# A gated cross-attention block: the feed-forward in two token halves, each half's head placed among other work

## The diff under test

A feed-forward goes through all experts for tokens 0 to 447 and then through all experts for tokens 448 to 895. It has 16 stages of 4 units in place of 8 stages of 8, so each expert's weights are loaded twice. Everything between attention and experts (turning and dividing the outputs, projection, update of `x`, normalization, router, gates) is a set of small functions, `head(L)`, that work on one half. Those for half 1 are called at fixed chunks of the last two batches of attention, those for half 2 at fixed units of half 1. In layer 1 the two normalizations become one, with a scale worked out from the variance, and the router of half 1 finishes in the experts' block. Keys and values for layer 1 are made at fixed units of layer 0's loop. The weights `w2_sb`, the router's tiles and the gates have memory of their own, and the check of the next layer's mask comes after half 1's head. The expert loops are unrolled.

```diff
+            def rstd_of(pool, i):
+                ts = slice(4 * i, 4 * i + 4)
+                pool.wait_ge(s["moments_ready"], 4 * i + 4)
+                nc.gpsimd.tensor_scalar(scales[:, 0, ts], mv[:, ts, 1], EPS, None, ALU.add).then_inc(s["rstd_ready"], 1)
+                if L == 1:
+                    nc.gpsimd.tensor_scalar(scales[:, 1, ts], mv[:, ts, 1], 1.0 + EPS, EPS * EPS, ALU.mult, ALU.add)\
+                        .then_inc(s["rstd_ready"], 1)
...
+            HEAD_AT = CH * (B - 2) + 7
+            def pe_head(pe, k):
+                if k == 0:
+                    pe.wait_ge(s["ring_done"], RING_ALL)
+                    pe.wait_ge(s["outputs_copied"], B // 2)
+                    for t in range(2):
+                        hd["turn"](pe, t, bank[t])
+                if k == 1:
+                    pe.wait_ge(s["v_copied"], v_count(B))
+                    hd["turn"](pe, 2, aux)
+                if k == 2:
+                    pe.wait_ge(h["divided"], 4)
+                    hd["turn"](pe, 3, bank[0])
+                if L == 0 and k == 7:
+                    hd["norm_turn"](pe, 0, bank[1])
+                if L == 0 and k == 9:
+                    hd["logits"](pe, 0, aux)
+                if L == 0 and k == 13:
+                    hd["gates_turn"](pe, 0, bank[0])
+                if L == 1 and k == 4:
+                    pe.wait_ge(h["divided"], 12)
+                    hd["columns"](pe, 0, aux)
+                if L == 1 and k == 6:
+                    hd["project"](pe, 0, bank[1])
+                if L == 1 and k == 12:
+                    hd["norm_turn"](pe, 0, bank[0])
+                if L == 1 and k == 14:
+                    hd["logits"](pe, 0, aux)
...
+            U, STAGES = FC, 2 * E
+            UNITS, LAG = U * STAGES, 4
+            def pe_next(pe, n):
+                if n in (16, 17, 24):
...
+                    next_k(pe, 0, th, tall[(1, 0, 1)[th]])
+                if n in (34, 38, 39):
...
+                    next_v(pe, f, tall[(1, 3, 0)[f]])
+                if n in (42, 46, 47):
...
+                    next_k(pe, 1, th, tall[(1, 3, 0)[th]])
+            def dve_head(dve, n):
+                if n in (4, 5, 6, 8):
+                    t = 4 + (4, 5, 6, 8).index(n)
+                    hd["outputs"](dve, t, tall[(0, 1, 2, 0)[t - 4]])
+                if L == 0 and n == 9 or L == 1 and n == 15:
+                    hd["update"](dve, 1, tall[2])
...
+                if L == 0 and n == 22 or L == 1 and n == 27:
+                    hd["router_rest"](dve, 1)
...
+                    for m in range(2, STAGES):
+                        load(sp, m)
+                        if m == E - 1:
+                            hd["store_gates"](sp, 1)
+                        load_gates(sp, m)
+                        if L == 0 and m == 10:
+                            stack_next(sp, 0)
...
+                    if L == 0:
+                        stack_next(sp, 1)
...
+                    for n in range(LAG):
+                        hidden(pe, n)
+                    if L == 1:
+                        hd["gates_turn"](pe, 0, tall[0])
+                    hd["begin_y"](pe, 0)
+                    for n in range(UNITS):
+                        if n + LAG < UNITS:
+                            hidden(pe, n + LAG)
+                        back(pe, n)
+                        pe_head(pe, n)
+                        if L == 0:
+                            pe_next(pe, n)
+                    turn_y(pe, 1, tall[1])
```

More of the change, by code:

```diff
@@ L140, in build @@
         w1_sb = ffb[:, 4 * HALF:4 * HALF + 1024].rearrange("p (b f) -> p b f", b=2)
[L141 to L147, removed]
+        gate_b = e_flat[:, 0:2 * HALF].rearrange("p (b n) -> p b n", b=2)
+        y_t = e_flat[:, 2 * HALF:3 * HALF]
+        hg_sb = [u_all[:, k, 0:B // 2, :].rearrange("p b q -> p (b q)") for k in range(4)]
+        w2_sb = sb("w2_sb", [P, 2, FC, D])
+        lg = sb("lg", [TR, 8, T // 2, E])
+        ls = sb("ls", [TR, 8, T // 2])
+        g_h = sb("g_h", [E, HALF])
+        scales = sb("scales", [TR, 2, T])
         resid = ctx_sb[0:TR, 1, 0:T * D].rearrange("r (t d) -> r t d", t=T)
@@ L279, in attention @@
+        def attention(L, h, hd):
             s = {n: sem(f"a{L}_{n}") for n in (
@@ new lines, in act_head @@
+            def act_head(act, k):
+                if L == 0 and k == 8:
+                    hd["norm_copy"](act, 0, bank[1])
+                if L == 0 and k == 11:
+                    hd["router_exp"](act, 0)
+                if L == 0 and k == 14:
+                    hd["gates_copy"](act, 0, bank[0])
+                if L == 1 and k == 5:
+                    hd["columns_copy"](act, 0, aux)
+                if L == 1 and k == 13:
+                    hd["norm_copy"](act, 0, bank[0])
+                if L == 1 and k == 16:
+                    hd["router_exp"](act, 0)
@@ new lines, in dve_head @@
+            def dve_head(dve):
+                for t in range(4):
+                    hd["outputs"](dve, t, (bank[0], bank[1], aux, bank[0])[t])
+                if L == 0:
+                    dve.wait_ge(w_late, W_LATE)
+                    dve.wait_ge(tg_done, 1)
+                hd["update"](dve, 0, bank[1])
+                hd["moments"](dve, 0)
+                hd["apply"](dve, 0)
+                hd["router_first"](dve, 0, aux)
+                if L == 0:
+                    hd["router_rest"](dve, 0)
@@ L491, in pe_batch @@
                         max_scores(pe, *step, masked)
-                    if b == B - 1 and c >= TURN_AT and c - TURN_AT < T - 1:
-                        turn_outputs(pe, c - TURN_AT)
+                    pe_head(pe, CH * b + c - HEAD_AT)
             def finish_batches(pe):
                 weigh(pe, B - 1, CH - 1)
-                turn_outputs(pe, T - 1)
             def find_flag(pe):
@@ L831, in _ @@
                             sp.wait_ge(s[f"mask_in{par}{th}"], 32 * (B // 2 if L == 0 else 1))
+                    for m in range(2):
+                        for load in ("load_w1", "load_b1", "load_w2"):
+                            hd[load](sp, m)
                     if L == 0:
                         load_next_mask(sp)
+                        hd["store_gates"](sp, 0)
                 @block.gpsimd
@@ L1026, in _ @@
                         dve_batch(dve, b)
[L1027 to L1030, removed]
+                    dve_head(dve)
                     if L == 0:
[L1032 to L1049, removed]
+                        check_next_mask()
                 @block.tensor
@@ L1076, in _, with experts @@
                     pe_rounds(pe)
[L1077 to L1089, removed]
+        def experts(L, h, hd):
             s = {n: sem(f"f{L}_{n}") for n in (
[L1091 to L1094, removed]
+                "hidden_ready", "gelu_ready", "gated_ready", "y_added", "y_copied", "y_turned", "y_summed", "x_updated",
+                "out_stored", "gate_in0", "gate_in1")}
             s.update({n: sem(f"next_{n}") for n in ((
@@ L1098, in experts @@
             NEXT_KEYS = 2
[L1099 to L1113, removed]
@@ L1115, in early @@
-            def early(n, k):
-                return isinstance(n, int) and n < k
-            NEXT_AT, COPY_AT = (0, 1, 4), (5, 6, 7)
-            def is_expert(e, n):
-                return isinstance(e, int) and e == n
-            def load(sp, e, par):
-                if not early(e, 2):
-                    sp.wait_ge(s["hidden_ready"], U * (e - 1))
-                sp.dma_start(w1_sb[:, par, :], fw1[e]).then_inc(s[f"w1_in{par}"], 16)
-                if not early(e, 2):
-                    sp.wait_ge(s["gelu_ready"], U * (e - 1))
-                sp.dma_start(b1_sb[:, par, :], fb1[e]).then_inc(s[f"w1_in{par}"], 16)
-                if not early(e, 2):
-                    sp.wait_ge(s["y_added"], U * (e - 1))
-                sp.dma_start(w2_sb[:, par, :, :], fw2[e]).then_inc(s[f"w2_in{par}"], 16)
@@ L1154, in back @@
-            def back(pe, e, r, par, u, last):
-                n = U * e + u
-                if u == 0:
-                    pe.wait_ge(s[f"w2_in{par}"], 16 * r + 16)
-                pe.wait_ge(s["gated_ready"], n + 1)
-                fc, half = u // 2, u % 2
-                nc.tensor.matmul(wide[1][:, half, 0:HALF], w2_sb[:, par, fc, :], hg_sb[:, u % 4, :],
-                                 start=False, stop=last and fc == FC - 1, skip_group_check=True)\
-                    .then_inc(s["y_added"], 1)
@@ L1165, in pe_expert @@
-            def pe_expert(pe, e, r, par, first, last):
-                for u in range(U):
-                    if u + LAG < U:
-                        hidden(pe, e, r, par, u + LAG)
-                    elif not last:
-                        hidden(pe, e + 1, r + par, 1 - par, u + LAG - U)
-                    back(pe, e, r, par, u, last)
-                    if L == 0 and is_expert(e, 1) and u in NEXT_AT:
-                        th = NEXT_AT.index(u)
-                        if th == 0:
```

(267 more changed lines are left out.)

357 lines of the change are left out of this document (198 added, 159 removed).

## What the kernel has to compute

```python
x = x + tanh(g_xattn[0]) * attention0(layernorm(x), ctx)          # 16 heads of 8, softmax over 1500 keys
x = x + tanh(g_ffn[0])   * moe_top1(layernorm(x))                 # 8 experts, 128 -> 512 -> 128
x = x + tanh(g_xattn[1]) * attention1(layernorm(x), ctx) @ Wout.T
x = x + tanh(g_ffn[1])   * moe_top2(layernorm(x))                 # norms once more inside, with gamma, beta; residual

# the feed-forward, all experts on all tokens
for ei in range(8):
    h = gelu(xn @ W1[ei] + b1[ei])
    y = h @ W2[ei] + b2[ei]
    out = out + y * gate[:, ei, None]      # gate is 0 where the router did not choose ei
```

## Baseline

| what | us |
|---|---|
| median of 3 runs | 1101.99 (1097.48 to 1102.79) |
| the profiled execution, its own time | 1098.52 |
| its span in the trace | 1096.7 |
| TensorE (PE) busy in the span | 958.5 (87%) |
| VectorE (DVE) busy | 644.1 (59%) |
| ScalarE (ACT) busy | 598.0 (55%) |
| mean granted clock of TensorE | 0.93 of full speed |

### One profiled run, no edit

The page is one execution under the profiler, slowest core; times in us unless marked ns, Lnnn a source line. Parts: engine busy times, 40 slices in busy tenths (PEclk is TensorE's granted clock), DMA queues, the critical chain, the costliest instruction groups (busy, mean ns, idle before and its releaser), DMA issues. The chain is left out here.

```text
span 1096.7 us, 36329 instructions
## 1 busy us (share of the span) xinstructions
PE 958.5 (87%) x15724; PEld 608.7 (56%) x15724; DVE 644.1 (59%) x893; ACT 598.0 (55%) x862; POOL 376.1 (34%) x513
## 2 busy tenths in 40 slices
PE   4269999999999986799955899999999998729997
PEld 3135666666666655555532466666666665624553
DVE  5756666666666665344436666666666666263443
ACT  5255666666666664454421566666666666404443
POOL 5545545554455400330000554455445540010000
PEclk8577999999999998899985999999999999958999
DMA  9885766666656522642604366456645640012221
GB/s 221 193 239 141 196 169 182 173 184 185 185 162 198 151 62 78 159 110 81 147 9 125 104 159 154 128 126 165 149 134 131 161 124 17 4 38 71 82 72 43
DMA packets 116883, 142.94 MB, mean 130 GB/s; under 512 B 20129, under 2 KB 104906, under 8 KB 116275
## 3 DMA queue, kind: packets, MB, share of 16 engines
q1 hardware_dynamic: 114754, 139.83, 48.0%
q10 hardware_dynamic: 1344, 0.58, 0.3%
q0 software_dynamic: 624, 0.17, 0.2%
HBM read 62.93 MB, written 0.67 MB: 58 GB/s over the span
## 5 line engine op out<-in xcount | busy, mean ns | idle before, releaser
L612 DVE TENSOR_REDUCE mx<-ring 120x2 f32<-120x1000 f32 x372 | 446.3, 1200 | 240.2 <-PE ring L384 240.2
L592 ACT ACTIVATE e_sb<-wide 128x896 f32<-128x896 f32 (+1 forms) x384 | 352.2, 918 | 236.1 <-PE wide L418 204.9
L441 PE MATMUL bank<-e_sb,v_sb 128*32 128x168 f32 (+1 forms) x3072 | 191.5, 321 | 3.3 <-ACT e_sb L592 2.3
L384 PE MATMUL ring<-shared,q_all 64*56 64x500 bf16 x1488 | 153.9, 403 | 30.7 <-DVE mx L612 20.1
L418 PEld LDWEIGHTS wide<-q_all,shared 64*128 64x128 bf16 x6144 | 109.4, 95 | 88.5 <-issue 78.3
L418 PE MATMUL wide<-q_all,shared 64*128 64x56 bf16 x6144 | 152.0, 187 | 4.6 <-DMA q_all<-shift_sb 4.2
L1201 DVE TENSOR_TENSOR u_all<-ffb,e_sb 128x448 f32<-128x448 f32 x128 | 81.9, 646 | 122.6 <-PE wide L1161 102.2
L342 PE MATMUL bank<-ctx_sb,w_k 128*128 128x250 f32 x352 | 124.5, 438 | 9.1 <-DMA ctx_sb<-in_ctx_t 6.8
L856 POOL TENSOR_TENSOR k_f<-k_f,k_hi 128x500 f32<-128x500 f32 x90 | 105.3, 1170 | 61.1 <-ACT k_f L550 54.8
L353 PE MATMUL bank<-w_v,ctx_sb 128*128 128x128 f32 (+1 forms) x696 | 124.6, 303 | 0.0
L1161 PE MATMUL wide<-u_all 128*128 128x448 f32 x256 | 118.4, 550 | 4.7 <-DVE u_all L1201 4.7
(11 more groups left out here) (182 smaller groups left out, 777.8 us busy)
## 6 DMA issues: line engine op xcount, KB each, us to landing
shared<-k_hi SPq DMA_DIRECT2D x288, 125.0 KB, 3.1
shared<-k_mid SPq DMA_DIRECT2D x192, 125.0 KB, 3.2
ctx_sb<-in_ctx_t SPq DMA_DIRECT2D x31, 750.0 KB, 5.4
shared<-k_lo SPq DMA_DIRECT2D x96, 125.0 KB, 3.4
mask_sb<-in_mask SPq DMA_DIRECT2D x102, 109.4 KB
e_sb<-gate_scratch SPq DMA_DIRECT2D x16, 448.0 KB, 3.7
shared<-in_mask SPq DMA_DIRECT2D x4, 1312.5 KB, 23.5
ffb<-in_fw SPq DMA_DIRECT2D x16, 256.0 KB, 2.5
```

Source lines behind the costliest of these rows:

```text
L384: m = nc.tensor.matmul(dst[64 * pp:64 * pp + S, h, 0:TK], q_all[side, 2 * i + pp, q0:q0 + S], k_stack[side, b % NK, 2 * i + pp, cols], sta ...
L441: nc.tensor.matmul(acc[32 * j:32 * j + 32, 0:3 * S], v_sb[0:keys(c), b % 2, c, j, 0:32], e_sb[0:keys(c), c % 3, 4 * S * j:4 * S * j + 3 * ...
L592: nc.scalar.activation(e_sb[0:keys(c), c % 3, :].rearrange("k (p h q) -> k p h q", h=2, q=S), wide[c % 2][0:keys(c), :, 0:4 * TR].rearrang ...
L612: nc.vector.tensor_reduce(out=mx[0:64 + S, b % 2, n // 4, n % 4, :], in_=ring_at(k)[0:64 + S, :, 0:TK], axis=AX, op=ALU.max).then_inc(s["r ...
```

## Timing with the edit

Faster: a run takes 0.51% less time than it did.

The changed kernel took 1095.93 us (median of 13 runs, 1090.75 to 1101.49), the kernel before 1101.17 us beside it. The ratio is 0.9949 (95% interval 0.9925 to 0.9972): faster by about half a per cent, 5 us, where 26 us had been forecast. The profiled execution took 1096.67 us.

The account below looks back on a forecast made before the run. Serial stretches, not an engine's rate, were taken to set the end where the change acts, with the loop after at TensorE's pace. Layer 0 about -6 and layer 1 about -20 made -26 us: 1076 us, between 1060 and 1091.

Parts of the forecast that it names:

- stretch before the experts, layer 0, with its lowered clock: Layer 0, last weighing of attention to first gated block: about 23 of 29.2 us go, and some 3 of lowered clock.
- the same, layer 1: Layer 1, last weighing of attention to first gated block: of 45.2 us about 14 stay and 31 go.
- end of layer 0 and change of layer: End of layer 0: with half the outputs to turn, about 1 us is gained.
- end of layer 1: End of layer 1: with half the outputs to turn, about 1 us is gained.
- moved work in the loop, layer 0: Layer 0 loop: half 2's head between units costs some 5 us, layer 1's keys and values near 6.
- moved work and router chain, layer 1: Layer 1 loop: half 2's head on TensorE costs some 6 us, the long router chain on VectorE 3.
- key stacking ahead of weights, layer 0: Layer 0 loop: SyncE's stacking takes 12.4 us of issuing against 6.0 us stages, so weights come late: about 8 us.
- gates' store ahead of loads, layer 1: Layer 1 loop: gates of the eighth stage queue behind the store of half 2's gates: about 4 us.
- handshakes in attention's last batches: Last attention chunks: handshakes cost about 1 us a layer.
- the price of the queue: SyncE's transfers delaying loads in the expert loops: about 8 us in layer 0 and 4 in layer 1.
- The 3 us for the router's long chain in layer 1: Layer 1 loop: the long router chain on VectorE costs 3 us.
- The rival with loads late in each of 28 later stages: Expert loops: weight and gate loads late, 2 us per stage, ending near 1108 us; chance of a slower kernel 0.06.

Follow-up runs that it names:

- the queue reordered: Changed kernel with layer 0's key stacking of both batches in thirds and layer 1's loads ahead of the gates' store: 1069.24 us, 0.9709 of the kernel before.

## Looking back

### Why the prediction was wrong

The forecast was 1076 us, 26 below the kernel before, from 1060 to 1091; the kernel took 1095.93. The direction was right, by half a per cent, and the time lies outside the range.

**The main cause.** The change does remove the serial work between attention and experts: 50.5 us of the two stretches. But the loops over the experts grew by 41.1 us, and about 20 us of that, with 3.6 us more at the change of layer, come from the order of the transfers that SyncE issues one after another, its queue. Stages of half the size, 6 us, leave no room for what had stood in it: 11.6 us of key stacking ahead of a stage's weights in layer 0, and in layer 1 a store that waits for half 2's gates ahead of the weights and gates of stages 7 and 8. With the queue reordered alone, and every matmul kept, the kernel took 1069.24 us, 26.7 us less than the changed kernel and 0.9709 of the kernel before (0.9665 to 0.9754); 23.7 us of it show at these three places in the traces. With only layer 0's stacking cut in thirds it took 1082.84 us; with only layer 1's loads ahead of the store, 1086.66 us.

Term by term, the forecast and what the traces show (work and queue are told apart by the kernel with the reordered queue):

| term | forecast, us | measured, us |
|---|---|---|
| stretch before the experts, layer 0, with its lowered clock | -26 | -22.5 |
| the same, layer 1 | -31 | -28.0 |
| end of layer 0 and change of layer | -1 | +3.0 |
| end of layer 1 | -1 | -1.1 |
| moved work in the loop, layer 0 | +11 | +12.9 |
| moved work and router chain, layer 1 | +9 | +8.1 |
| key stacking ahead of weights, layer 0 | +8 | +10.3 |
| gates' store ahead of loads, layer 1 | +4 | +9.8 |
| handshakes in attention's last batches | +2 | +4.5 |

The forecast column makes -25. The forecast itself gave 6 us to layer 0 and 20 to layer 1, together 26, where its terms make 7 and 18. The other column makes -3.2 before rounding; a drift of 1.6 us ahead of any new work brings the traces to their -1.6. The medians say 5.

- **The step that failed: the price of the queue.** That stacking and the store would delay loads was foreseen, but at 8 and 4 us, and nothing was put down for the second stacking, whose last transfer left SyncE 3.4 us after the end of layer 0's loop. They cost 10.3, 9.8 and, by the reordering at the change of layer, 3.6 us. The waits themselves were near the forecast in layer 0 (7.95 us) and longer in layer 1 (5.89). What was left out is what follows a wait: after the first the clock was at 0.50 of full speed for 3.5 us, after the second at 0.55 for 5.6 us, and with the queue reordered the same matmuls took 1.9 and 4.1 us less in the two loops. Wait and slow matmuls together make 9.9 us in layer 0 and 10.0 in layer 1, about the 10.3 and 9.8 that the queue cost there. For the store only the gates of stage 7 were counted, while `w1` and `b1` of stage 8 stood behind it too. That explains little: VectorE began with those gates only 0.85 us before TensorE got the weights, so by an estimate (1031.99, and a quarter of 2.23 us for the first of four products) the gates alone would have held TensorE, after one more matmul, until about 1032.6 us in place of 1032.84. These three places make 12 of the 22 us by which sum and trace differ.
- **The stretches that were to go were oversized by 6.5 us.** In layer 0, 6.75 us stay, near the estimate of 6, but the lower clock, for which 3 us had been put down, stays as well: it was 0.51 from 430 to 440 us. (The 22.5 us are the stretch alone; what the clock costs behind it is in the loop's rows.) In layer 1, 17.1 us stay and not 14: TensorE begins the new block 3.2 us after attention's last matmul, and the gates, ready at 968.00, are turned only at 969.80, behind first units at the lower clock (0.66 from 960 to 970 us).
- **Handshakes in attention's last batches** stand at 2.5 and 2.0 us, not 1 each. How much of it is handshakes is not shown: in the five kernels with the change the same instructions took 40.97 to 43.04 us in layer 0, against 40.00 before.
- **What held:** the moved work in both loops, 21.0 us with the queue reordered and 18.5 with the weight loads left out too, where 20 had been forecast; and a shorter end of the kernel. The 3 us for the router's long chain in layer 1 are not seen as a wait: TensorE stood 0.5 us for it.
- **The rival with loads late in each of 28 later stages** did not come: in the changed kernel TensorE waited for a stage's weights four times, 16.2 us in all, 13.8 of them in the two waits above. With no weights loaded in these stages at all, and the queue in order, the kernel took 1064.40 us against 1069.24. The 1108 us named for this rival do not follow from its terms: 28 times 2 us on top of 1076 would be 1132, or 1120 without the two queue terms already in it.

### What to carry to other kernels

When a loop's stages are cut in half, lay the queue that feeds them out anew: each block of transfers must fit into the idle part of one stage, and nothing that waits for late data may stand ahead of loads that the next stage needs, at the time when the matmul that runs ahead asks for them. Price a wait of TensorE with the slow matmuls behind it, and compare the busy and idle time of the whole loop before and after: here 8 to 10 us of idle time in each loop, where there had been 0.9, led straight to the queue.

### What the runs showed of the hardware that was not expected

In the last batch of layer 0 TensorE paused in the middle of eight matmuls that had no wait between them. The timeline of the changed kernel:

```profile
430.65 0.49 PE L695 MATMUL bank<-e_sb,v_sb 128*32 128x168 f32 x2 [2.34 <-issue]
```

The profile names nothing that it waited for. With the same instructions on TensorE up to there, the pause was 0.86, 1.72 and 2.26 us in three of the other kernels, and the fourth has none in its rows. What sets its length stays open. That instructions came late is not shown: between 427 and 432 us the queue that brings instructions moved two packets, but between 405 and 440 us it moved seven, and six in the kernel without the pause.

Behind the pause the clock was low (0.51 from 430 to 440 us). Yet the feed-forward starts at the lower level in the kernel without the pause too, which is the one with the weight loads left out:

```profile
434.23 3.33 PE L1459 MATMUL ring<-xt,ffb 128*128 128x448 f32 x4 [3.66 <-PEq L1075]
```

There TensorE had no matmul for 3.66 us at the change of block, and the first four passes took 3.33 us where two take 0.92 at full clock; the changed kernel has 2.80 and 3.32 us at the same place. So the pause is not what brings the experts' first units to the lower clock.
